# One polynomial of the adjacency in place of three diffusion steps, and a mixture normalised in row-sum units

**Profiler page.** How to read it: one execution, slowest core, us unless ns; L and a number is a source line. 1 busy time by engine, 2 the same in 40 slices (tenths; PEclk the granted TensorE clock), 3 DMA queues, 4 the chain that set the end, 5 groups by cost and what they waited for, 6 DMA issues and landing times.

```text
span 212.9 us, 2978 instructions
## 1 busy us (share of the span) xinstructions
PE 204.5 (96%) x1034; PEld 145.0 (68%) x1034; DVE 151.2 (71%) x433; ACT 70.0 (33%) x162; POOL 21.1 (10%) x36
## 2 busy tenths in 40 slices
PE   6999999999999999999999999999888999999994
PEld 4786465577577999874476888789684464588741
DVE  3799999978899662169365967989973688946302
ACT  2712866234220102145021158970155302104200
POOL 3860010000111100000024000000110002110000
PEclk9999999999999999999999999999999999999999
DMA  5999799945032230019000000000009200000002
GB/s 164 336 388 390 231 419 414 407 193 190 8 108 93 61 136 0 3 53 323 18 0 3 2 0 0 3 0 0 0 5 291 101 0 0 2 3 0 0 0 99
DMA packets 8957, 23.65 MB, mean 111 GB/s; under 512 B 2408, under 2 KB 2408, under 8 KB 8944
## 3 DMA queue, kind: packets, MB, share of 16 engines
q1 hardware_dynamic: 8656, 23.42, 30.5%
q10 hardware_dynamic: 288, 0.07, 0.1%
HBM read 22.95 MB, written 0.52 MB: 110 GB/s over the span
## 4 chain that ended last, share of the span: by engine, by line
PE 81%; DVE 15%; issue 2%; POOL 0%; ACT 0%; POOLq 0%; DVEq 0%
PE bank L1224 11%; PE bank L1316 10%; PE bank L1328 10%; PE bank L1198 9%; PE bank L1273 7%; PE bank L1372 6%; PE bank L1235 3%; PE bank L1279 3%; DVE ring L817 3%; PE bank L1386 3%; PE bank L1280 2%; PE bank L1340 2%; PE bank L1212 2%; DVE ring L820 2%; PE bank L1342 2%; PE bank L1341 2%
## 5 line engine op out<-in xcount | busy, mean ns | idle before, releaser
L1224 PE MATMUL bank<-raw,xT 128*128 128x512 f32 x56 | 25.0, 595 | 0.0
L316 POOL TENSOR_TENSOR rstd<-veps,minus_half 128x1 f32<-128x1 f32 x14 | 8.5, 609 | 151.3 <-DVE veps L590 128.5
L1316 PE MATMUL bank<-xT,raw 128*128 128x256 f32 x96 | 22.6, 385 | 0.0
L1372 PE MATMUL bank<-iota_bf 128*128 128x256 bf16 x134 | 20.1, 302 | 1.7 <-DVE iota_bf L793 1.7
L1328 PE MATMUL bank<-raw,ring 128*128 128x512 f32 x48 | 21.2, 594 | 0.0
L817 DVE TENSOR_SCALAR ring<-iota_bf,edges,radix 128x128 bf16<-128x128 bf16 x64 | 19.5, 340 | 0.0
L1316 PEld LDWEIGHTS bank<-xT,raw 128*128 128x128 f32 x96 | 17.6, 190 | 2.4
L1372 PEld LDWEIGHTS bank<-iota_bf 128*128 128x128 bf16 x134 | 14.6, 113 | 5.6 <-DVE iota_bf L793 1.7
L1224 PEld LDWEIGHTS bank<-raw,xT 128*128 128x128 f32 x56 | 10.2, 190 | 11.1 <-issue 11.0
L1328 PEld LDWEIGHTS bank<-raw,ring 128*128 128x128 f32 x48 | 9.0, 190 | 10.5 <-issue 10.4
L411 ACT ACTIVATE ring<-iota_bf,turn 128x256 bf16<-128x256 bf16 x32 | 13.3, 498 | 5.0 <-DVE turn L802 3.1
(11 more groups left out here) (267 smaller groups left out, 382.8 us busy)
## 6 DMA issues: line engine op xcount, KB each, us to landing
raw<-in_up SPq DMA_DIRECT2D x6, 512.0 KB, 9.3
raw<-in_down SPq DMA_DIRECT2D x6, 512.0 KB, 13.9
raw<-in_k SPq DMA_DIRECT2D x4, 512.0 KB, 5.8
raw<-in_q SPq DMA_DIRECT2D x4, 512.0 KB, 6.5
raw<-in_v SPq DMA_DIRECT2D x4, 512.0 KB, 7.5
raw<-in_out SPq DMA_DIRECT2D x4, 512.0 KB, 6.4
raw<-in_gat SPq DMA_DIRECT2D x4, 512.0 KB, 8.9
raw<-in_gnn SPq DMA_DIRECT2D x2, 512.0 KB, 11.1
```

Source lines behind the costliest of these rows:

```text
L1224: ins = mm(bank[banks[t]][:, :], xT_at(c, t), w.at(c), start=c == 0, stop=c == C - 1)
L1316: ins = mm(half(m // 2, m % 2), w.at(c, m * P, (m + 1) * P), xT_at(c), start=c == 0, stop=c == C - 1)
L1372: mm(half(b, 0), iota_bf[:, 0:P], iota_bf[:, :], start=True, stop=True)
```

**Starting point.**

| | before |
|---|---|
| time, median of 3 | 215.12 us (214.13 to 215.65) |
| span of the profiled execution | 212.9 us |
| TensorE matmul busy | 204.5 us (96%), 1034 instructions |
| TensorE weight load busy | 145.0 us (68%) |
| VectorE busy | 151.2 us (71%) |
| ScalarE busy | 70.0 us (33%) |
| GpSimd busy | 21.1 us (10%) |
| chain that ended last | TensorE 81%, VectorE 15%, issue 2% |
| granted TensorE clock | 9 tenths or more in all 40 slices |

**Computes.**

```python
h = x @ W + b
adj = zeros(256, 256); adj[row, col] = 1; adj[col, row] = 1
adj = adj + eye(256)
adj = adj / maximum(adj.sum(axis=1, keepdims=True), 1.0)
out = w[0] * h
cur = h
for i in range(3):
    cur = adj @ cur
    out = out + w[i + 1] * cur
gnn = relu(out)
mix = (o - mean(o)) * rsqrt(var(o) + 1e-5) * gamma      # o: linear attention's output product
xb = x + gnn + mix                                      # as the kernel sums them
y = experts(layernorm(xb)); x = xb + y                  # then layer 1 (GAT, attention, experts)
```

**Change tried.** The three steps become one product. With L the linked matrix, D the reciprocal row sums and R the row sums, the kernel forms D L (`walk`, split high and low), then L times it, adds `w[2] D L` and scales by `w[3]` terms (`inner`, split again), then L times that plus `w[1] L + w[0] R` (`reach`). `reach`, as the left operand, times h in plain f32 gives the diffused rows multiplied by their row sum. The mixture is put in the same units: its epsilon and variance are scaled by the squared reciprocal row sum, x by the row sum, and the following layer norm takes an epsilon scaled by the squared row sum. The summed rows are divided by the row sum later. Two operations of the mixture move from VectorE to ScalarE and GpSimd; out0's products are cut in halves between the small squares; some small products and `idle_turns` are moved or taken out.

```diff
-        cur_hi = both_hi[:, :, :].rearrange("p i (t n) -> p i t n", t=T)
-        cur_lo = both_lo[:, :, :].rearrange("p i (t n) -> p i t n", t=T)
-        diffused = sb("diffused", [P, T, D])
-        b_down1 = diffused[0:EXPERTS[1], 0, :]
+
+
+        def square(b, i):
+            return b[:, i, 0:T * N].rearrange("p (t n) -> p t n", t=T)
+
+        walk_hi, walk_lo = square(both_hi, 0), square(both_lo, 0)
+        inner_hi, inner_lo = square(both_hi, 1), square(both_lo, 1)
+        reach = xn[:, 0, :].rearrange("p (t n) -> p t n", t=T)
+        x_rows = sb("x_rows", [P, T, D])
+        b_down1 = x_rows[0:EXPERTS[1], 0, :]
         mixed = v
         count = sb("count", [P, T, N])
         countT = sb("countT", [P, T, N])
         linked = sb("linked", [P, T, N], f32r)
         far = sb("far", [P, T, N])
+        inner = far
...
-        degree = sb("degree", [P, T])
-        degree_w = sb("degree_w", [P, STEPS, T])
+        degrees = sb("degrees", [P, 8, T])
+        degree, row_sum, degree_sq, row_sum_w, eps_degree, eps_row_sum = (degrees[:, i, :] for i in range(6))
+        degree_w = degrees[:, 6:8, :]
...
-            roots(1)
+            for t in range(T):
+                pool.wait_ge(var_ready, T + t + 1)
+                nc.gpsimd.tensor_tensor(rstd[:, t:t + 1], veps[:, t:t + 1], minus_half[:, t:t + 1], ALU.pow)\
+                    .then_inc(rstd_ready, 1)
+                pool.wait_ge(mix_scaled, t + 1)
+                nc.gpsimd.tensor_tensor(mixed[:, t, :], mixed[:, t, :], x_rows[:, t, :], ALU.add).then_inc(mix_ready, 1)
...
-            def diffuse(i, banks):
-                for t in range(T):
-                    act.wait_ge(step_full, T * i + t + 1)
-                    nc.scalar.activation(cur_hi[:, (i + 1) % 2, t, :], bank[banks[t]][:, :], ACT.Copy,
-                                         scale=degree[:, t:t + 1]).then_inc(cur_rounded, 1)
+            def walk_high():
+                act.wait_ge(degree_ready, 1)
+                act.wait_ge(linked_ready, 2)
+                for t in range(T):
+                    nc.scalar.activation(walk_hi[:, t, :], linked[:, t, :].bitcast(f32), ACT.Copy,
+                                         scale=degree[:, t:t + 1]).then_inc(walk_rounded, 1)
+
+            def inner_high():
+                for t in range(T):
+                    act.wait_ge(inner_made, t + 1)
+                    copy(inner_hi[:, t, :], inner[:, t, :]).then_inc(inner_rounded, 1)
...
-            for t in range(T):
-                act.wait_ge(hr_ready, t + 1)
-                copy(cur_hi[:, 0, t, :], hr[:, t, :]).then_inc(cur_rounded, 1)
             yT_part(0, (4, 5))
-            act.wait_ge(linked_ready, 2)
+            walk_high()
             copy(count[:, :, :], bank[3][:, :].rearrange("p (c n) -> p c n", c=T)).then_inc(count_ready, 1)
-            act.wait_ge(degree_ready, 1)
-            diffuse(0, (2, 7))
-            diffuse(1, (3, 4))
+            inner_high()
+            for t in range(T):
+                act.wait_ge(centred_ready, t + 1)
+                act.wait_ge(rstd_ready, T + t + 1)
+                nc.scalar.activation(mixed[:, t, :], mixed[:, t, :], ACT.Copy, scale=rstd[:, t:t + 1])                    .then_inc(mix_scaled, 1)
...
-                V.tensor_scalar(veps[:, t:t + 1], mv[:, t, 1:2], EPS, None, ALU.add).then_inc(var_ready, 1)
+                if by is None:
+                    ins = V.tensor_scalar(veps[:, t:t + 1], mv[:, t, 1:2], eps, None, ALU.add)
+                else:
+                    ins = V.tensor_scalar(veps[:, t:t + 1], mv[:, t, 1:2], by, eps, ALU.mult, ALU.add)
+                ins.then_inc(var_ready, 1)
...
+            go(V.tensor_scalar(far[:, :, :], countT[:, :, :], 1.0, None, ALU.min))
             hidden_rows(0)
-            context(6)
-            hidden_rows(1)
-            dve.wait_ge(countT_ready, 2)
-            go(V.tensor_scalar(far[:, :, :], countT[:, :, :], 1.0, None, ALU.min))
             settle()
             dve.wait_ge(count_full, 1)
             go(V.scalar_tensor_tensor(linked[:, :, :], bank[3][:, :].rearrange("p (c n) -> p c n", c=T), 1.0,
@@ -877,76 +900,88 @@
             for t in range(T):
                 sl = linked[:, t, t * P:(t + 1) * P]
                 V.tensor_tensor(sl, sl.bitcast(f32), ident[:, :], ALU.add).then_inc(linked_ready, 1)
+            context(6)
             dve.wait_ge(linked_ready, 2)
-            go(V.tensor_reduce(degree[:, :], linked[:, :, :].bitcast(f32), AX.X, ALU.add))
-            settle()
-            go(V.tensor_scalar(degree[:, :], degree[:, :], 1.0, None, ALU.max))
-            settle()
-            V.reciprocal(degree[:, :], degree[:, :]).then_inc(degree_ready, 1)
+            go(V.tensor_reduce(row_sum[:, :], linked[:, :, :].bitcast(f32), AX.X, ALU.add))
+            settle()
+            go(V.tensor_scalar(row_sum[:, :], row_sum[:, :], 1.0, None, ALU.max))
+            settle()
+            V.reciprocal(degree[:, :], row_sum[:, :]).then_inc(degree_ready, 1)
+            hidden_rows(1)
+            dve.wait_ge(degree_ready, 1)
+            assert STEPS == 3
+            go(V.tensor_scalar(row_sum_w[:, :], row_sum[:, :], diffusion[:, 0:1], None, ALU.mult))
+            for i in range(2):
+                go(V.tensor_scalar(degree_w[:, i, :], degree[:, :], diffusion[:, i + 2:i + 3], None, ALU.mult))
+            go(V.tensor_tensor(degree_sq[:, :], degree[:, :], degree[:, :], ALU.mult))
+            go(V.tensor_tensor(eps_row_sum[:, :], row_sum[:, :], row_sum[:, :], ALU.mult))
+            for t in range(T):
+                go(V.tensor_scalar(reach[:, t, :], linked[:, t, :].bitcast(f32), diffusion[:, 1:2], None, ALU.mult))
+            settle()
+            go(V.tensor_scalar(eps_degree[:, :], degree_sq[:, :], EPS, None, ALU.mult))
+            go(V.tensor_scalar(eps_row_sum[:, :], eps_row_sum[:, :], EPS, None, ALU.mult))
+            for t in range(T):
+                go(V.tensor_scalar(inner[:, t, :], linked[:, t, :].bitcast(f32), degree_w[:, 0, t:t + 1], None, ALU.mult))
+            for t in range(T):
+                sl = reach[:, t, t * P:(t + 1) * P]
+                go(V.scalar_tensor_tensor(sl, ident[:, :], row_sum_w[:, t:t + 1], sl, ALU.mult, ALU.add))
+            for t in range(T):
+                dve.wait_ge(walk_rounded, t + 1)
+                V.scalar_tensor_tensor(walk_lo[:, t, :], linked[:, t, :].bitcast(f32), degree[:, t:t + 1],
+                                       walk_hi[:, t, :].bitcast(f32), ALU.mult, ALU.subtract).then_inc(walk_ready, 1)
             dve.wait_ge(b_down_ready, 1)
             for t in range(T):
-                dve.wait_ge(cur_rounded, t + 1)
-                V.tensor_tensor(cur_lo[:, 0, t, :], hr[:, t, :], cur_hi[:, 0, t, :].bitcast(f32), ALU.subtract)\
-                    .then_inc(cur_ready, 1)
-            for t in range(T):
-                go(V.tensor_scalar(diffused[:, t, :], hr[:, t, :], diffusion[:, 0:1], None, ALU.mult))
-            dve.wait_ge(degree_ready, 1)
-            for i in range(STEPS):
-                go(V.tensor_scalar(degree_w[:, i, :], degree[:, :], diffusion[:, i + 1:i + 2], None, ALU.mult))
-            STEPB = ((2, 7), (3, 4), (2, 7))
-            def diffuse(i):
-                settle()
-                for t in range(T):
-                    src = bank[STEPB[i][t]][:, :]
-                    if i < STEPS - 1:
-                        dve.wait_ge(cur_rounded, T * (i + 1) + t + 1)
-                        V.scalar_tensor_tensor(cur_lo[:, (i + 1) % 2, t, :], src, degree[:, t:t + 1],
-                                               cur_hi[:, (i + 1) % 2, t, :].bitcast(f32), ALU.mult, ALU.subtract)\
-                            .then_inc(cur_ready, 1)
-                for t in range(T):
-                    add_step(i, t)
-            def add_step(i, t):
-                dve.wait_ge(step_full, T * i + t + 1)
-                V.scalar_tensor_tensor(diffused[:, t, :], bank[STEPB[i][t]][:, :], degree_w[:, i, t:t + 1],
-                                       diffused[:, t, :], ALU.mult, ALU.add).then_inc(step_read, 1)
+                go(V.tensor_scalar(x_rows[:, t, :], xa[:, t, :], row_sum[:, t:t + 1], None, ALU.mult))
+            settle()
+            for t in range(T):
+                dve.wait_ge(twice_full, T)
+                V.scalar_tensor_tensor(inner[:, t, :], bank[2][:, t * N:(t + 1) * N], degree_w[:, 1, t:t + 1],
+                                       inner[:, t, :], ALU.mult, ALU.add).then_inc(inner_made, 1)
+            for t in range(T):
+                dve.wait_ge(inner_rounded, t + 1)
+                dve.wait_ge(inner_made, t + 1)
+                V.tensor_tensor(inner_lo[:, t, :], inner[:, t, :], inner_hi[:, t, :].bitcast(f32), ALU.subtract)\
+                    .then_inc(inner_ready, 1)
             def mixture(t):
                 dve.wait_ge(o_full, t + 1)
-                variance(1, t, bank[t][:, :])
```

(144 more changed lines are left out.)

**After the run.** Faster: a run takes 0.59% less time than it did.

With the change the kernel took 214.04 us (median of 20 executions, 212.32 to 215.64), before it 215.34 us (20 executions, 214.05 to 216.18). The ratio is 0.9941, with a 95% interval of 0.9916 to 0.9967: about 0.6% faster, where 2% was forecast. The span of the profiled execution went from 212.9 to 212.2 us.

A forecast was written before the change was run, and what follows sets the result against it. TensorE's fixed order was taken to bound the stretch, closely followed by VectorE's chain of reads. TensorE's terms sum to 19.3 us, the second chain's to 20.0, so `up0` starts 4.3 earlier: 215.1 - 4.3 = 210.8 us, range 209.2 to 212.8.

The forecast's parts named there:

- the gates' chain and the experts keep their distances: Behind the start of `up0`: later work keeps its spacing, so nearly all of the 4.3 us is kept, giving 210.8 us.
- The small products of eight matmuls and 16 columns: TensorE ahead of `up0`: four small products of layer 1 were entered at 3.2 us together.
- The earlier start: Start of `up0`, at 75.97 us before: forecast about 4.3 us earlier, as the second chain ends last at 20.0 us.
- out0's products: TensorE ahead of `up0`: entered at 7.1 us in the 19.3 us that replace the waiting.
- the two small squares: TensorE ahead of `up0`: eight 256-column products each, 2 to 3 us together, entered at 3.0.
- GpSimd's addition of a 128x512 tile: Second chain, after ScalarE's scaling: 512 columns with two inputs, taken as 1.8 us from 2.78 for 128x1024.
- that fill waits: TensorE's 24.35 us from first output product to `up0`: part is products on constants, there to fill waits.
- The way to the other side: Ahead of `up0`: GpSimd additions over 4 us, lower clock while TensorE waits, 217 us; slower by over 1% had chance 0.03.

**Why the prediction was wrong.**

- **The main cause.** The change shortened the stretch ahead of the experts, as forecast, and the granted TensorE clock took most of the gain back. In the profiled execution the clock was 0.57 on average from 68 to 76 us (the first dip), and it fell once more near 117 us (the second); in the execution profiled before the change both stretches were at 1.00. The change takes out 51 products on constants, 43 of them ahead of `up0`, the experts' first product. With the change whole and 20 constant products of 256 columns put between its small products, the kernel took 211.01 us, 1.7% less than before (ratio 0.9826, interval 0.9765 to 0.9888), and the profiled span was 208.6 us against 212.9. The change without them had a ratio of 0.9941 (0.9916 to 0.9967). By the ratios the missing constant products cost about 2.5 us of a gain of 3.7.
- **The step that failed: "the gates' chain and the experts keep their distances".** Behind the start of `up0` the prediction subtracted nothing. It took durations from rows at full clock, 7.15 us for the first 32 matmuls, into a schedule that no longer holds that clock; they took 8.75. The small products of eight matmuls and 16 columns, entered at 0.8 us each, and the second tile's gate logits, of the same size, took 1.7 and 1.9 us for the last two ahead of `up0`. In the profiled execution `up0` started 3.8 us earlier than before, its first part ended 2.2 us earlier and the program 0.7: the second dip took 1.6. Where the clock was 1.00 the distances did hold: from the first matmul of the down product (`L1364`, before `L1328`) to the first f32r product of layer 1 (`L1376`, before `L1340`) it is 20.4 us in both.
- **The earlier start was sized too small, and its agreement with one run is luck.** The prediction said that `up0` would start 4.3 us earlier. It started 5.4 us earlier, at 70.55 us, where the small products were cut to a quarter and constants filled their time, with the clock at 1.00. The second tile was ready at the same time there as in the change (its transposes start at 68.19 and 68.24 us), so about 5.4 is my estimate for the change at full clock too. Three terms were too long: out0's products took 6.5 us from start to start, not 7.1, the two small squares 2.4, not 3.0, and GpSimd's addition of a 128x512 tile 1.27, not 1.8. The run with the change whole and 20 constant products started `up0` exactly 4.3 us earlier, but it has 20 products that the prediction had not. By these rows the clock took 1.6 us ahead of `up0`, 1.6 in its first part and 1.6 in the second dip, and left about 0.7 of the 5.4.
- **The products on constants were counted as filling only.** The prediction called them products "that fill waits" and let them go with the waits. They did more. Taken out of the kernel before, 43 of them and nothing else, they left the clock at 0.50 for about 17 us, and the kernel took 219.09 us (ratio 1.0212). Put into a kernel in which the small products were cut to a quarter, 20 of them moved the ratio from 0.9960 to 0.9812.
- **The way to the other side named the clock, with a condition that the change did not meet.** The prediction tied a lower clock to TensorE waiting, and gave "slower" 3% and the outcome, within 1%, 10%. TensorE hardly waited: it was busy 7.71 of the 8 us ahead of the fall, the longest wait in them being 0.29 us, but after 63.8 us with matmuls of 16 columns and transposes only. The Trainium skill, TensorE: Matmul & The Clock Gate, section "Why this matters for your kernels", ties such falls to idle gaps between bursts of matmuls. The change's trace doesn't agree with it as far as the instruction rows go: the clock fell behind a stretch whose longest gap was those 0.29 us. Two other kernels did have a gap ahead of the fall: 1.63 us with the small products cut to a quarter and no constants, and 1.38 us in the kernel before without its constants. The two levels that the Trainium skill gives on that page, in the section "What's actually happening", 1.2 and 2.4 GHz, agree with the 0.50 and 1.00 of the stretches.
- **The handoffs were innocent.** Moving the mixture's scaling to ScalarE and its addition to GpSimd put two more handoffs on the path; the second tile was normalised 4.5 us earlier than before all the same, and the fastest kernels of this study have every one of them.
- **The clock orders the single executions too.** The change's 20 executions fall into three clusters by their mean clock: 212.3 to 212.8 us at 0.981 to 0.984, 213.9 to 214.3 at 0.974 to 0.976, 215.4 to 215.6 at 0.967 to 0.968. None reached the 0.99 to 1.00 of every execution of the kernel before in the later comparisons. Of those, the ones at 0.998 and above took 214.0 to 215.0 us and the ones at 0.990 to 0.992 took 215.5 to 215.9. With the constants back two of four executions had 1.00 and took 210.2 and 210.4 us.
- **Left open.** What sets the second dip, near 117 us, isn't settled. It was absent from the profiled execution in which the constant products behind the experts were set back, and also from one in which they were as in the change. As 11 of 26 later executions of the kernel before had a mean clock of 0.990 to 0.992, the mean that another kernel's profile had with the second dip alone, it may not come from the change; no profile shows where those executions lost their clock. Nor is it shown which property of the missing products matters: the constant products have more columns than the small ones, are bf16 where those are f32, and fill waits as well. And the two halves of the change, the polynomial and the row-sum units, were not timed apart.

**What to carry to other kernels.**

When a change removes waits on TensorE, look at what used to fill them, and at what is left in the row ahead of the next long product. A stretch of narrow matmuls can be nearly fully busy in the profile and still be followed by the lower clock, as it was here, so check the granted clock of the new profile before looking for the lost time anywhere else. Constant products are worth their place when the products behind them lose more at half clock than the constants take. Here 20 of them took about 1.1 us by estimate (`up0` at 71.63 us against 70.55, which the change would reach at full clock) and brought the median from 214.0 to 211.0 us (ratios 0.9941 and 0.9826). And profile more than one execution, or look at the mean clock of all of them: one profile of the kernel before showed full clock, and nearly half of its later executions did not have it.

**What the runs showed of the hardware.**

The busy share of TensorE did not tell the clock that followed: TensorE was 95% busy from 60 to 68 us before the change and 96% after it, and the mean clock of the next 8 us was 1.00 in the one and 0.57 in the other. At 0.50 a group of eight matmuls of 16 columns took 1.87 us where it had taken 0.96. The f32r products of 256 columns, each with its own weights, started 0.12 us apart, and those of 512 columns 0.23 us. And the time of one and the same program went in steps with its mean clock: about 212.6, 214.1 and 215.5 us at 0.984, 0.975 and 0.968.
